# Router products of a graph and expert layer: high and low weights side by side as one 16-column operand, halves added on VectorE

## The diff under test

The router's weights are laid out so that, for each half of the 256 features, the 8 high columns and the 8 low columns stand side by side. One product of the high part of x2T with all 16 columns takes the place of two products with 8 columns each. The product of the low part of x2T with the 8 high columns stays, and adds to the first 8 columns of the result. A group has 16 router products where it had 24. The PSUM region of the logits is 64 columns wide, where it was 32, and begins where the transposes' region begins in the same bank. VectorE adds the bias to the first halves, waits, and adds the second halves; r_lg is signalled by the second addition.

```diff
-        wrs = sb("wrs", [128, 2, 2, EXP], f32r)
+        wrs_t = sb("wrs", [128, 2, 2, EXP], f32r)
+        wrs = wrs_t[:, :, :, :].rearrange("p c h e -> p h c e")
...
-        ML = B[7][:P, D + 2 * P:D + 2 * P + TG * EXP]
+        ML = B[7][:P, D:D + 2 * TG * EXP]
...
             def softmax(q):
                 dve.wait_ge(S["r_ps"], q + 1)
-                dve.tensor_tensor(lg[:, :, :], ML.rearrange("p (t e) -> p t e", t=TG), bc_out(br_b[:, :], TG), ALU.add)\
-                    .then_inc(S["r_lg"], 1)
+                parts = ML.rearrange("p (t h e) -> p t h e", t=TG, h=2)
+                dve.tensor_tensor(lg[:, :, :], parts[:, :, 0, :], bc_out(br_b[:, :], TG), ALU.add)\
+                    .then_inc(S["r_sum1"], 1)
+                dve.wait_ge(S["r_sum1"], q + 1)
+                dve.tensor_tensor(lg[:, :, :], parts[:, :, 1, :], lg[:, :, :], ALU.add).then_inc(S["r_lg"], 1)
...
                 for t in range(TG):
                     w = slice(t * P, t * P + P)
-                    out = ML[:, EXP * t:EXP * t + EXP]
+                    at = 2 * EXP * t
                     for k in range(2):
-                        pe.matmul(out, x2T[:, 0, k, w], wrs[:, 0, k, :], start=k == 0, stop=False)
-                        pe.matmul(out, x2T[:, 0, k, w], wrs[:, 1, k, :], start=False, stop=False)
-                        ins = pe.matmul(out, x2T[:, 1, k, w], wrs[:, 0, k, :], start=False, stop=k == 1)
+                        pe.matmul(ML[:, at:at + 2 * EXP], x2T[:, 0, k, w], wrs_t[:, k, :, :].rearrange("p h e -> p (h e)"),
+                                  start=k == 0, stop=k == 1, skip_group_check=True)
+                        ins = pe.matmul(ML[:, at:at + EXP], x2T[:, 1, k, w], wrs_t[:, k, 0, :], start=False,
+                                        stop=k == 1, skip_group_check=True)
                 ins.then_inc(S["r_ps"], 1)
```

More of the change, by code:

```diff
@@ L242, in build @@
             "mt_ps mt_hi mt_lo mp_ps mp_free st_ready var_ready std_ready rs_ready nmr_ready xn2_ready "
-            "g_ps g_act g_hi g_lo r_ps r_lg r_max r_sub r_exp r_sum w_ready xg_in bs_in0 bs_in1 bs_in2 bs_in3 pa_ps pa_free row_added bs_used "
+            "g_ps g_act g_hi g_lo r_ps r_sum1 r_lg r_max r_sub r_exp r_sum w_ready xg_in bs_in0 bs_in1 bs_in2 bs_in3 pa_ps pa_free row_added bs_used "
             "l1_ps l1_act l1_hi l1_lo l2_ps l2_act l2_hi l2_lo y_ps y_used out_sent"
```

## What the kernel has to compute

```
xn = layernorm(x)
x = x + gnn(xn, edges) + mixer(xn)
# ffn(layernorm(x)[None]): the mean over the batch of one is the row itself
feat = mean(x, axis=0)
w = softmax(feat @ Wr + br, axis=-1)
h = relu(bn1(einsum('bfd,edh->bfeh', x, W1) + b1))
h = relu(bn2(einsum('bfeh,ehk->bfek', h, W2) + b2))
y = einsum('bfeh,ehd->bfed', h, Wo) + bo
out = einsum('bfed,fe->bfd', y, w)
```

## Baseline

| what | value |
|---|---|
| runs | 825.55, 825.76, 835.62 us (median 825.76) |
| profiled execution: time, span | 829.42 us, 827.7 us |
| TensorE granted clock, mean | 0.982 of full speed |
| TensorE products busy | 754.1 us, 91% of the span |
| TensorE weight loads busy | 689.4 us, 83% |
| VectorE, ScalarE, GpSimd busy | 521.8, 440.4, 494.8 us (63%, 53%, 60%) |
| share of TensorE in the chain of waits that ended last | 80% |

### Profiler output for the unedited kernel

One profiled execution on the slowest core, in us unless ns is written; L12 is line 12 of the kernel. 1 busy time (PEld: TensorE's weight loads), 2 busy tenths in 40 slices (PEclk: granted clock), 3 DMA queues, 4 the chain that ended last, 5 costly groups with the idle time before them and its releaser, 6 DMA issues.

```text
span 827.7 us, 13885 instructions
## 1 busy us (share of the span) xinstructions
PE 754.1 (91%) x4490; PEld 689.4 (83%) x4490; DVE 521.8 (63%) x1141; ACT 440.4 (53%) x748; POOL 494.8 (60%) x492
## 2 busy tenths in 40 slices
PE   1844999967899999999999999999999999998995
PEld 1632777756799899999999999999999999987995
DVE  6877787786567665656565655666555656555443
ACT  2965343326656556555555556555655555555552
POOL 4106777775557777777677777777777777300000
PEclk9999999998899999999999999999999999999998
DMA  9927567739423435333433353333533334100000
GB/s 211 350 82 212 177 183 211 231 108 374 135 73 104 119 102 162 111 107 106 149 117 106 106 161 106 109 108 100 162 106 106 106 111 119 51 0 23 2 1 22
DMA packets 53565, 104.12 MB, mean 126 GB/s; under 512 B 13818, under 2 KB 36826, under 8 KB 53335
## 3 DMA queue, kind: packets, MB, share of 16 engines
q0 software_dynamic: 22624, 61.96, 25.7%
q1 hardware_dynamic: 29895, 36.20, 14.0%
q10 hardware_dynamic: 1008, 5.51, 1.7%
HBM read 87.55 MB, written 19.29 MB: 129 GB/s over the span
## 4 chain that ended last, share of the span: by engine, by line
PE 80%; DVE 7%; POOL 4%; issue 3%; DMA 2%; ACT 2%; SPq 1%; ACTq 0%; DVEq 0%; POOLq 0%
PE bank L1420 11%; PE bank L1573 6%; PE bank L1575 6%; PE bank L1574 6%; PE bank L1555 5%; PE bank L1556 5%; PE bank L1541 5%; PE bank L1561 5%; PE bank L1542 5%; PE bank L1543 5%; POOL G L464 3%; PE bank L1398 2%; PE bank L1399 2%; PE bank L1400 2%; DMA p_rowv<-row_in 2%
## 5 line engine op out<-in xcount | busy, mean ns | idle before, releaser
L464 POOL DMA_INDIRECT G<-table_d,win x448 | 472.8, 1055 | 167.7 <-issue 138.3
L671 ACT ACTIVATE t<-bank,bnbi,bnsc 128x448 f32<-128x448 f32 x224 | 156.0, 723 | 140.5 <-PE bank L1561 73.2
L1155 DVE TENSOR_TENSOR h<-t,h 128x896 fp32r<-128x896 f32 x112 | 121.8, 1093 | 163.9 <-ACT h L681 163.3
L681 ACT ACTIVATE h<-t 128x896 fp32r<-128x896 f32 x112 | 105.7, 951 | 69.1 <-PE bank L1575 68.8
L1573 PE MATMUL bank<-whi,h 128*112 128x256 f32 x448 | 129.2, 288 | 3.8 <-DVE acc L1244 3.8
L1574 PE MATMUL bank<-wlo,h 128*112 128x256 f32 x448 | 127.9, 285 | 0.0
L1575 PE MATMUL bank<-whi,h 128*112 128x256 f32 x448 | 127.8, 285 | 0.0
L1420 PE MATMUL bank<-G,oh 128*112 128x512 f16 x448 | 112.9, 396 | 1.1 <-DMA G<-table_d,win 1.1
L1420 PEld LDWEIGHTS bank<-G,oh 128*112 128x112 f16 x448 | 100.0, 283 | 2.2 <-issue 1.2
L1541 PE MATMUL bank<-x2T,whi 128*128 128x448 f32 x224 | 89.1, 398 | 0.9 <-DVE x2T L1171 0.9
L1244 DVE SCALAR_TENSOR_TENSOR acc<-bank,wn,acc 112x256 f32<-112x256 f32 x196 | 81.6, 475 | 7.8 <-PE bank L1575 7.8
(11 more groups left out here) (241 smaller groups left out, 1287.0 us busy)
## 6 DMA issues: line engine op xcount, KB each, us to landing
G<-table_d,win POOLq DMA_INDIRECT x448
xnT_d<-xT SPq DMA_DIRECT2D x28, 224.0 KB, 2.6
xg<-xnT_d SPq DMA_DIRECT2D x7, 896.0 KB, 5.8
wraw<-wffn_in ACTq DMA_DIRECT2D x7, 768.0 KB, 8.5
x_all<-x_in SPq DMA_DIRECT2D x4, 784.0 KB, 13.4
self_d<-xn SPq DMA_DIRECT2D x4, 784.0 KB, 8.4
xc_d<-x_in SPq DMA_DIRECT2D x1, 3136.0 KB, 19.6
bs<-xc_d SPq DMA_DIRECT2D x28, 112.0 KB, 2.1
```

Source lines behind the costliest of these rows:

```text
L464: pool.indirect_dma_start(G[:, u, s, :], None, table_d, bass.IndirectOffsetOnAxis(ap=win[:, t, u * US + s, 0:1], axis=0),).then_inc(S[f"ga ...
L671: act.activation(buf[:, c, :], banks[c][:, 0:GN], ACT.Relu, bias=bnbi[:, l, e, c:c + 1], scale=bnsc[:, l, e, c:c + 1]).then_inc(S[name + " ...
```

## On the chip

The edit saved 0.73% of the run time.

| what | before | after |
|---|---|---|
| median of 20 runs each, same session | 832.0 us (825.55 to 838.97) | 825.67 us (820.65 to 829.99) |
| ratio, 95% interval | 1 | 0.9927 (0.9904 to 0.9950) |
| profiled execution: time, span | 829.42, 827.7 us | 823.39, 821.7 us |
| TensorE products: busy, count | 754.1 us, 4490 | 738.2 us, 4434 |

The change saves 0.73%, which is 6.1 us of 832 (4.2 to 8.0 us by the interval). The three runs that stood ahead of the prediction had a median of 825.76 us; with twenty, the same kernel has 832.0 us. So the two medians of the larger set are to be compared, or the two profiled spans, 6.0 us apart.

What follows compares the result with a forecast made beforehand. TensorE's instruction stream was taken to bound the middle groups. 4.0 - 0.2 + 0.1 = 3.9 us saved, less some tenths for dearer 16-column products, gave 825.76 - 3.7 = 822.1 us, range 820.4 to 824.2 us.

Steps and rivals of the forecast that it cites:

- Products bound by their weight load: Router products, middle groups: 16 columns cost the same 0.1 us as 8; eight fewer save 0.8 us a group, 4.0 in five.
- GpSimd's room: GpSimd's gathers beside the router: GpSimd still waits 1.8 us for TensorE once a group, so 0.8 us fits in.
- The missing term: TensorE's clock: From 300 to 700 us TensorE was taken as 100% busy, its instruction stream setting the time; no clock term for middle groups.
- VectorE's addition: One more VectorE operation a group, 0.18 us plus a handoff, about 0.22 us; hidden in the middle groups.
- The edges: First and last groups, where TensorE waits for VectorE: the end 0.2 us later from the first, perhaps 0.1 us kept in the last.
- A slower end: Longer first-group idle lengthens half clock, gathers run dry later, 16-column products cost over 0.15 us more each: about 828 us.
- The level: Whole kernel: starting time of 825.76 us, from which 3.7 us was taken to give 822.1 us.

## Review

### Why the prediction was right in direction and too small

The main cause of the gain is TensorE's instruction stream in the middle groups, in two parts of like size in the traces: eight products fewer a group, and no half clock behind a shorter run of narrow products. The kernel went from 832.0 to 825.67 us (ratio 0.9927, 0.9904 to 0.9950), 6.1 us. The two profiled spans are 6.0 us apart: 3.7 us for the products in five groups and 3.0 us for the clock, less 0.6 us of longer waiting at the last group.

**Products bound by their weight load: right.** The forecast was that a 16-column product costs what an 8-column one does, 0.1 us, since both hide behind the load of 112 columns of weights. It does; the router run went from 2.28 to 1.50 us, and a group without a half-clock stretch from 89.4 to 88.5 us. Over five groups 4.0 us were forecast; the products gave 3.7, since four groups kept 0.8 to 0.9 us each and one only 0.15 us (below, GpSimd's room).

**The missing term: TensorE's clock.** The forecast added 4.0 us for the middle groups, -0.2 for the first and +0.1 for the last, and had no term for the clock behind the router, though one of the 100 us stretches that it took as 100% busy had a mean clock of 0.98. In the profile of the kernel before, two of the five middle routers of 24 products are followed, 0.8 us behind their end, by 3.4 us at half clock (1.2 of 2.4 GHz), in which the output layer's products come every 0.21 instead of 0.12 us; such a group takes 90.9 instead of 89.4 us. With 16 products none of the five is. That is 3.0 us of the 6.0 us between the two spans, and the step of the prediction that failed. It is shown by runs: with 24 products and the new layout and addition the two stretches stayed (ratio 1.0020, groups of 90.9 us); with 32 products four of five groups had one and the kernel was 9.2 us slower (6.5 to 12.0), more than the 4.0 us of the products; with the 24 products split in 12 and 12 in the middle groups alone there was none, and the four intervals between middle routers took 357.4 instead of 360.6 us. The timed ratio of that last run, 0.9963 (0.9926 to 1.0000), agrees with 3 us but doesn't prove it by itself. The timed executions say the same as the traces: their granted clock over the whole kernel is on average 0.955 before, 0.953 with 24 products and the addition and 0.949 with 32 products, the three with such stretches, and 0.957 to 0.960 in the five kernels without. TensorE was busy without a gap from the router run into the output layer in all of them. The Trainium skill, "TensorE: Matmul & The Clock Gate", section "What's actually happening", has the clock set by how busy the engine has lately been. The profile's busy share of the products can't stand for that measure: it is 100% both where the clock falls and where it doesn't. What the clock answers to in these runs is not shown beyond their length and their place.

**VectorE's addition: right.** It was put at 0.2 us at the first group and hidden in the middle. With 24 products and the addition, the first wait was 1.07 us instead of 0.85, and the other intervals agreed with the kernel before within 0.2 us. The timed ratio, 1.0020 (0.9992 to 1.0047), allows up to 3.9 us and so bounds it only loosely.

**The edges: right in mechanism, a little off in size.** The forecast was that TensorE would only wait longer there. Its wait for the logits of the first group went from 0.85 to 1.86 us and for the last group's weights from 1.26 to 1.83 us. The last part of the kernel, behind the last router, is 0.6 us longer, against 0.8 us saved ahead of it: 0.2 us kept where 0.1 was forecast. The first group can't be read so finely: the first router ended 2.9 us later in the profile after, and the group behind it was 2.9 us shorter. A slower end was to come, if at all, from a longer half-clock stretch at the first group; it was shorter, 3.4 us behind the router instead of 6.8, and a second one 20 us later was gone. That isn't the change's doing: a kernel with the first 24 products whole showed the same.

**GpSimd's room: right for most groups, and now used up.** The forecast was that 0.8 us a group fits into GpSimd's 1.8 us of waiting for TensorE. GpSimd then waits 0.30 us, which is its usual distance between two gathers. One group in the middle kept only 0.15 us of its gain (89.2 us, with 0.4 us of TensorE waiting for gathered rows), so some 0.7 us did not fit there. With eight more products taken away nothing more was gained (827.66 us against 831.21, ratio 0.9958), while TensorE waited 4.1 us for gathered rows between 303 and 740 us. Part of the room had come from the half-clock stretches: between 303 and 720 us GpSimd waited 7.5 us for TensorE in the kernel before, and 2.4 us with the same products split in 12 and 12 in the middle groups.

**The level: wrong.** The predicted 822.1 us stood on a median of three runs, 825.76 us. Twenty runs of the same kernel have 832.0 us, from 825.55 to 838.97. That shift of 6.2 us is larger than the change's own effect, so the absolute time fell outside 820.4 to 824.2 us although the direction was right. The level alone does not explain the miss: the same saving of 3.7 us from 832.0 us gives 828.3 us (826.6 to 830.4), and 825.67 us is below that too. In shares of the level, the forecast was -0.45% and the measured change -0.73% (-0.96 to -0.50).

What stays open: how the products and the clock share the gain in other executions than the one traced of each kernel, and what sets off the half clock at the first group. The two traces with 95.0 and 95.2 us from the first router to the second have some 10 us of half clock in that interval; of the six others, with 91.9 to 93.4 us, five have 3.4 us and one some 6.5. The end of the first router moved from 207.2 to 214.8 us over the eight traces; the three that have it before 208.1 us show no half clock from 100 to 197 us, and the five others do. Why the groups shrank by 0.9 us where eight products at 0.098 us make 0.79 us wasn't looked into.

### What to carry to other kernels

Where narrow products are bound by the load of their stationary operand, put operands that share it side by side as moving columns; the addition of the halves is cheap on an engine with room. Count the price of a long run of narrow products also behind it: cut the granted clock finely around such runs before forecasting, since a mean of 0.98 over 100 us was 1.5 us a time here, and the mean over a whole kernel can point the wrong way. And before counting on more of the same, look at how long the next engine still waits for this one: here one step used GpSimd's room, and a second one brought nothing. Take the level of a forecast from more than three executions where they spread by 10 us.

### What the runs showed of the hardware

- The granted clock fell to one half behind 2.3 us of 8-column products that followed one another every 0.1 us, with the product and weight-load rows 100% busy. It fell 0.3 to 1.2 us behind the run's end and stayed down for 3.4 us. In the middle groups it fell behind two of five such runs in each of two kernels, four of five runs of 3.1 us, and behind none of 25 groups with runs of 1.5, 1.2 or 0.8 us.
- A start flag seems to reach beyond its own columns. Where two sums in different columns of one bank each began with a start flag, one after the other, before the first was complete, the output came out with a relative error of 0.18. The changed kernel has one flagged product for both halves. The Trainium skill, "PSUM — Partial Sum Buffer", section "The four PSUM rules", says the same: two groups that are open at once in one bank and quadrant can't both use the flag, since the second makes the first group's next product overwrite. The run with 24 products and two halves agrees with this, though which part of the sum was lost wasn't read out.
